# Two-layer graph kernel: a fifth gathered row tile, lists placed by TensorE and VectorE, all transposes on TensorE

## The chip, the cores and the metric

The kernel runs on one core of one Trainium2 chip. The metric is the device time of one execution in microseconds (us), lower is better. TensorE's granted clock is given by the profile as a share of 2.4 GHz.

## What is computed

Node features `x` (2048 x 512) and a weighted adjacency matrix `adj` (2048 x 2048, about 0.1% of its entries nonzero, and its diagonal) go through two layers:

```
h = relu(layernorm(x))
hq = round(min(h / act_alpha, 1) * 15)            # 4-bit steps
wq = round(clip((w - mean(w)) / std(w) / wgt_alpha) * 7)
s  = relu(hq @ wq, scaled)
sq = round(min(s / act_alpha2, 1) * 15)
x1 = x + (adj @ sq) * scales
h2 = relu(layernorm(x1))
out = x1 + factor @ h2      # second layer, masked attention over pairs
```

The second layer's mask keeps, for each node, those entries of `adj` that are exactly 1, and the diagonal. Where no entry is exactly 1, `factor` is the identity, and `out = x1 + h2`. The kernel computes this, counts along the way whether an entry of 1 (or another exception) occurs, and has a general path behind a flag, which isn't taken with these inputs.

## The kernel before, in words

There are T = 16 row tiles of 128 nodes and D = 512 features. `adj` arrives transposed in chunks of 2048 columns a partition, 1 MB each. To keep float32 accuracy a chunk is split in two parts: `hi` is its float16 form (ScalarE, lines 519 to 533), `lo` the difference (`raw - hi`, VectorE or GpSimd), and TensorE multiplies `hi` with `sup_h` and `lo` with `sup`. `sup` and `sup_h` are the same 16 tiles of quantised support values in two types.

**First stage.** Step j of 18 makes support tile j-1 and adds support tile j-2 into the four row tiles 0 to 3. The chain of one tile j: VectorE's statistics (`stats`, `normalise`; pairs of tiles, `first_ln`), GpSimd's centre, root and product (lines 779 to 786), ScalarE's `round_h` (552), the transpose, VectorE's `bound_hT` (1044), TensorE's `support` (1351), ScalarE's `relu_sup` (562), VectorE's `quantise_sup` (1057: `sup_h`, then `sup`), and TensorE's `aggregate_first` (1368), which also wants piece j of `hi` and `lo` (a piece is a quarter of a chunk, `split_piece` 519). Tiles below TURN = 6 are transposed by TensorE, the others by a DMA on SP's queue (457 to 462) into `h_iT`. `lo` pieces 0 and 10 to 19 are GpSimd's (`POOL_LO`, 72; `lo_of_piece`, 751), 1 to 9 VectorE's (1062). GpSimd begins a piece when its `hi` is there.

**Gathered tiles.** Row tiles 9, 11, 13, 15 (`SPARSE`) are not multiplied densely. Their chunks are loaded in halves (`load_half` 365, from ScalarE's queue, line 629), and VectorE finds with a maximum over each block of 128 which columns have an entry in the row tile (`flag_half` 1069). `list_values` (1076) turns this into node numbers, TensorE transposes them (`list_members` 1385), and six rounds of `find` (1091) pack up to 48 members into each of 32 lists. `find_places` (1097) adds offsets; SP writes the lists to memory and reads them back turned (`turn_lists`, 429), so that `at_sb` holds an address a partition. GpSimd then issues indirect DMAs: three blocks of 128 rows of `adj_g` (`gather_rows` 818) and three of stored support rows (`gather_sup` 829) for each tile, with a root for the second normalisation behind each set (lines 847 to 859). ScalarE's `split_high` and `widen` and VectorE's `split_rest` prepare the parts; `aggregate_picked` (1399) is 8 matmuls instead of 32.

**Second stage.** TensorE takes row tiles 4 to 15 in order (1479). Each dense one needs `hi` (`split_hi`, 528) and `lo` (`split_lo` 1113, VectorE) of its chunk, in two buffers (`PARTS` = 2). VectorE's order is written out by hand, lines 1248 to 1335: `list_values`, `split_lo(5)`, `take_members`, the finds, `find_places`, and then `residual(t)` (1256: x1, its statistics and variance, when TensorE is done with tile t), `split_lo`, `split_rest`, `result(t)` (1118) in turn; a tile is stored by SP when its result is there. ScalarE's order (650 to 687) mixes `split_hi`, `screen_ones` (the look for entries of 1 in each dense chunk), `relu2`, `split_high` and `widen`. The last tile is done in two halves (`last_residual`, `last_result`).

Each engine runs its instructions in order, and waits on semaphores stand ahead of the instruction.

## Time and profile before

| | us |
|---|---|
| three executions, median (lowest, highest) | 138.81 (137.13, 142.38) |
| the profiled execution | 136.78 |
| its span, first to last instruction | 135.0 |
| TensorE matmuls busy | 116.1 |
| VectorE busy | 114.0 |
| ScalarE busy | 96.2 |
| GpSimd busy | 70.1 |

The profiled execution's time is 1.8 us more than its span. Busy times overlap; a matmul is shown with its modelled length, so starts of following instructions tell more than durations. The mean granted clock is 0.987 of 2.4 GHz.

### The profile page before, as it was taken

The numbers are of one execution on the slowest core, as the hardware profiler recorded it, in microseconds if no ns is written. First come the engines' busy times: TensorE is split into PE (matmuls) and PEld (weight loads), VectorE is DVE, ScalarE is ACT, GpSimd is POOL, SyncE is SP. The second block draws the span as 40 slices with busy tenths as digits, with TensorE's granted clock in tenths as the row PEclk, the third lists the DMA queues.
The fourth block names the chain that finished last, engine by engine and source line by source line (L and its number), as shares of the span: only waits on it lengthen the run. The fifth ranks groups of instructions, "written<-read, shape, count | busy, mean of one in ns | idle before, by whom it ended". The sixth has DMA issues, their size and how long they took to land.

```text
span 135.0 us, 1932 instructions
## 1 busy us (share of the span) xinstructions
PE 116.1 (86%) x558; PEld 70.0 (52%) x558; DVE 114.0 (84%) x249; ACT 96.2 (71%) x145; POOL 70.1 (52%) x104
## 2 busy tenths in 40 slices
PE   0299999978997699979999999999999999999700
PEld 0296445534644265534565757484755757648500
DVE  0789999858987996986899999999949999999990
ACT  3668787776749979754999997989807889936200
POOL 2454634233850853993000067997797897880120
PEclk9999999999999999999999999999999999999995
DMA  4999999999499999999787199813825333426413
GB/s 150 323 428 393 402 419 385 324 211 223 92 300 343 196 249 286 314 388 415 238 308 318 9 319 387 345 57 121 300 68 168 123 107 131 136 78 233 158 64 106
DMA packets 18288, 32.45 MB, mean 240 GB/s; under 512 B 7841, under 2 KB 10658, under 8 KB 16738
## 3 DMA queue, kind: packets, MB, share of 16 engines
q1 hardware_dynamic: 15730, 24.29, 54.6%
q10 hardware_dynamic: 1584, 5.64, 13.0%
q0 software_dynamic: 960, 2.36, 6.1%
q8 instruction: 6, 0.10, 0.3%
q14 instruction: 8, 0.07, 0.2%
HBM read 24.66 MB, written 6.30 MB: 229 GB/s over the span
## 4 chain that ended last, share of the span: by engine, by line
DVE 26%; issue 21%; POOL 18%; DMA 11%; PE 10%; ACT 4%; DVEq 0%; ACTq 0%; POOLq 0%
POOL narrow L836 7%; DMA raw<-adj_t 6%; DVE st L1015 5%; PE acc L1361 5%; POOL raw L824 5%; POOL rs L743 4%; DVE ring L1122 4%; DVE x_sb L1260 4%; DMA h_iT<-h_i 3%; PE acc L1379 2%; PE acc L1374 2%; DVE most L1072 2%; DVE lo L1115 2%; ACT z_sup L567 2%; DVE sup_h L1059 2%
## 5 line engine op out<-in xcount | busy, mean ns | idle before, releaser
L1441 PE MATMUL acc<-sup,lo 128*128 128x512 f32 x128 | 32.0, 402 | 0.0
L1435 PE MATMUL acc<-sup_h,hi 128*128 128x512 f16 x128 | 29.0, 380 | 0.0
L1441 PEld LDWEIGHTS acc<-sup,lo 128*128 128x128 f32 x128 | 24.0, 188 | 5.7
L540 ACT ACTIVATE junk<-raw,below 128x2048 uint8<-128x2048 f32 x12 | 23.9, 1993 | 0.4
L824 POOL DMA_INDIRECT raw<-adj_g,at_sb x12 | 11.9, 993 | 19.4 <-DMA at_sb<-at_d 16.4
L1379 PE MATMUL acc<-sup,lo 128*128 128x512 f32 x64 | 21.6, 449 | 0.3 <-DVE sup L1060 0.3
L1435 PEld LDWEIGHTS acc<-sup_h,hi 128*128 128x128 f16 x128 | 11.9, 98 | 15.4 <-issue 2.2
L1015 DVE BATCH_NORM_STATS2 st<-x_sb 128x6 f32<-128x512 f32 x29 | 19.4, 685 | 0.4
L1361 PE MATMUL acc<-w_q,h_qT 128*128 128x512 bf16 x64 | 16.4, 381 | 3.3 <-DVE h_qT L1055 3.2
L836 POOL DMA_INDIRECT narrow<-sup_d,at_sb x12 | 17.0, 1417 | 3.7 <-issue 3.7
L1374 PE MATMUL acc<-sup_h,hi 128*128 128x512 f16 x64 | 17.1, 380 | 1.6 <-DVE sup_h L1059 1.6
L743 POOL TENSOR_TENSOR rs<-ve,minus_half 128x2 f32<-128x2 f32 (+2 forms) x16 | 14.2, 891 | 6.4 <-DVE ve L1025 6.1
L1115 DVE TENSOR_TENSOR lo<-raw,hi 128x2048 fp32r<-128x2048 f32 x7 | 16.0, 2282 | 1.8 <-ACT hi L532 1.8
L532 ACT ACTIVATE hi<-raw 128x2048 f16<-128x2048 f32 x7 | 13.3, 1906 | 5.3 <-PE acc L1379 3.4
L755 POOL TENSOR_TENSOR lo<-raw,hi 128x512 fp32r<-128x512 f32 x11 | 12.9, 1186 | 6.1 <-ACT hi L525 6.0
L567 ACT ACTIVATE z_sup<-acc,cn 128x512 int16<-128x512 f32 x16 | 10.9, 681 | 6.8 <-PE acc L1361 6.8
L1379 PEld LDWEIGHTS acc<-sup,lo 128*128 128x128 f32 x64 | 11.9, 189 | 4.5 <-DVE sup L1060 0.9
L559 ACT ACTIVATE h_i<-x_sb,nb,rs 128x512 int16<-128x512 f32 x14 | 11.1, 806 | 3.5 <-POOL nb L786 3.5
L589 ACT ACTIVATE ring<-x_sb,mv 128x512 f32<-128x512 f32 x15 | 10.0, 710 | 3.7 <-DVE ve L1025 2.7
L525 ACT ACTIVATE hi<-raw 128x512 f16<-128x512 f32 x20 | 12.3, 617 | 0.0
L1122 DVE SCALAR_TENSOR_TENSOR ring<-ring,rs,x_sb 128x512 f32<-128x512 f32 x15 | 10.6, 749 | 2.0 <-POOL rs L743 2.0
L583 ACT ACTIVATE wide<-narrow 128x1536 fp32r<-128x1536 f16 x4 | 6.0, 1488 | 7.5 <-DMA narrow<-sup_d,at_sb 7.5
(117 smaller groups left out, 154.5 us busy)
## 6 DMA issues: line engine op xcount, KB each, us to landing
raw<-adj_t SPq DMA_DIRECT2D x11, 1024.0 KB, 5.1
raw<-adj_t ACTq DMA_DIRECT2D x8, 512.0 KB, 5.6
out<-ring SPq DMA_DIRECT2D x15, 256.0 KB
x_sb<-x SPq DMA_DIRECT2D x3, 1024.0 KB, 14.0
sup_d<-sup_h SPq DMA_DIRECT2D x4, 512.0 KB
w_sb<-weight SPq DMA_DIRECT2D x4, 258.0 KB, 4.1
raw<-adj_t ACTq DMA_DIRECT2D x1, 1024.0 KB, 5.6
x_sb<-x SPq DMA_DIRECT2D x1, 512.0 KB, 5.7
```

The source lines that it names most:

```text
L540: nc.scalar.activation(junk[:, :], raw[:, k % RAW, :], ACT.Relu, bias=below[:, :], accum_out=screen[:, k:k + 1]).then_inc(screened, 1)
L743: nc.gpsimd.tensor_tensor(rs[:, a:a + m], ve[:, a:a + m], minus_half[:, 0:m], ALU.pow).then_inc(r_ready, 1)
L824: nc.gpsimd.indirect_dma_start(picked(n)[:, j * P:(j + 1) * P], None, adj_g, bass.IndirectOffsetOnAxis(ap=at_sb[:, 0, n * BLOCKS + j:n * B ...
L836: nc.gpsimd.indirect_dma_start(narrow[:, n, j * D:(j + 1) * D], None, sup_d, bass.IndirectOffsetOnAxis(ap=at_sb[:, 1, n * BLOCKS + j:n * B ...
L1015: return nc.vector.bn_stats(st[:, t, :], x_sb[:, t, :])
L1115: nc.vector.tensor_tensor(lo[:, k % PARTS, :], raw[:, k % RAW, :], hi[:, k % PARTS, :], ALU.subtract).then_inc(lo_ready, 1)
L1122: nc.vector.scalar_tensor_tensor(ring[:, t % RING, :], ring[:, t % RING, :], rs[:, t:t + 1], x_sb[:, t, :], ALU.mult, ALU.subtract).then_i ...
L1361: ins = nc.tensor.matmul(ps_S[j % 2][:, :], h_qT[:, j % 2, k * P:(k + 1) * P], w_q[:, k, :], start=(k == 0), stop=(k == KD - 1))
L1374: nc.tensor.matmul(acc[t][:, :], part(hi, k % PARTS, at), sup_h[:, j, :], start=(j == 0), stop=False)
L1379: ins = nc.tensor.matmul(acc[t][:, :], part(lo, k % PARTS, at), sup[:, j, :], start=False, stop=(j == T - 1))
L1435: nc.tensor.matmul(bank[:, cols], part(hi, k % PARTS, j), sup_h[:, j, cols], start=(j == 0), stop=False)
L1441: ins = nc.tensor.matmul(bank[:, cols], part(lo, k % PARTS, j), sup[:, j, cols], start=False, stop=(j == T - 1))
```

## The change

It does five things.

- Row tile 14 becomes a gathered one. `flag_half` has ten halves, loads of halves begin at step 9, and each buffer that held four sets is used again for the fifth (`TAKEN` = 4): its own block is loaded by SP ahead of `store(6)`, and GpSimd waits with it until row tile 9 is done.
- The lists are no longer turned through memory. Five small matmuls spread the 40 lists over the partitions (`spread_lists`, in row tile 5 between its first and second parts), and VectorE picks and offsets the places (`list_offsets`, `place_lists`). GpSimd prepares the constants for this in its blocks `a == 10` and `a == 12`.
- All sixteen tiles are transposed by TensorE; `bound_hT` reads PSUM always.
- GpSimd's `lo` pieces now begin at piece 8 and each waits until the support tile of the same number is written. Pieces 8 and 9 stand in the block `a == 12`, behind the constants of the output. The `lo` part of row tile 5 goes from VectorE to GpSimd, as four pieces. TensorE waits for both tiles piece by piece.
- VectorE's subtractions for `lo` and `rest` are written as `scalar_tensor_tensor` with a factor of 1. Its order in the second stage and ScalarE's are adapted, and the list transposes move up into the first part of row tile 4.

The diff, cut to what the text speaks of:

```diff
-SPARSE = (9, 11, 13, 15)
+SPARSE = (9, 11, 13, 14, 15)
...
-    TURN = 6
-    AHEAD, FURTHER = 8, 12
+    AHEAD = 8
...
-    WIDE = 2
-    POOL_LO = [0] + list(range(10, 4 * (GT + 1)))
+    WIDE, TAKEN = 2, 4
+    POOL_LO = [0] + list(range(8, 4 * (GT + 1)))
...
-        second_roots = [(0, GT), (4, 4), (8, 2), (10, 2)] + [(t, 1) for t in range(12, T)]
+        second_roots = [(0, GT), (4, 3), (7, 1), (8, 2), (10, 2)] + [(t, 1) for t in range(12, T)]
...
+            elif k == GT + 1:
+                eng.wait_ge(lo_five, 4)
             else:
-                eng.wait_ge(lo_ready, k - GT)
-
-        def base_at(i):
-
-            return base[:, 1 + S + i:2 + S + i]
+                eng.wait_ge(lo_ready, k - GT - 1)
...
-            def turn_lists():
-
-                sp.wait_ge(found_ready, 2)
-                sp.dma_start(at_d.rearrange("y (q s) -> q y s", s=PICKED), found_at[0:S * LISTS, :, :]).then_inc(at_out, 16)
-                sp.wait_ge(at_out, 16)
-                for y in range(2):
-                    sp.dma_start(at_sb[:, y, :].rearrange("p (n j) -> p n j", j=BLOCKS),
-                                 at_d[y].rearrange("(n p j) -> p n j", n=S, j=BLOCKS)).then_inc(at_in, 16)
...
-            for j in range(TURN, T):
-                wait_h(sp, j)
-                if j >= TURN + SLOTS:
-
-                    wait_hT(sp, j - SLOTS)
-                sp.dma_start_transpose(h_iT[:, j % SLOTS, :, :], h_i[:, j % SLOTS, :]).then_inc(h_turned[j % SLOTS], 16)
-                if j == 11:
-
-                    load_adj(GT)
...
+                if t == 6:
+                    load_own(4)
...
-                if SLOTS <= j < SLOTS + TURN:
+                if j >= SLOTS:
                     act.wait_ge(hqT_in_psum, j - SLOTS + 1)
-                elif j >= SLOTS + TURN:
-                    act.wait_ge(h_turned[j % SLOTS], 16 * ((j - SLOTS - TURN) // SLOTS + 1))
...
-                elif 11 <= j < 15:
-                    load_half(act, j - 7)
-
-                for t in (j + 1, j + 2, j + 3):
-                    if t < T and t == j + (1 if t < AHEAD else 2 if t < FURTHER else 3):
+                elif 9 <= j < 15:
+                    load_half(act, j - 5)
...
+                for t in (j + 1, j + 2):
+                    if t < T and (t < AHEAD and t == j + 1 or t >= AHEAD and t == j + 2):
...
+                if j in (8, 12):
+                    k = 3 if j == 8 else GT
+                    act.dma_start(raw[:, k, :], adj_t[k]).then_inc(adj_in[k], 16)
...
+                    pool.wait_ge(wq_ready, KD)
+                    nc.gpsimd.memset(steps[:, 0, :], float(SPAN + 1)).then_inc(steps_zero, 1)
+                    nc.gpsimd.memset(steps[:, 1, :], float(SPAN)).then_inc(steps_zero, 1)
+                    nc.gpsimd.iota(list_base[:, 2:2 + S], pattern=[[LISTS * (SPAN + 1), S]], base=0, channel_multiplier=0,
+                                   allow_small_or_imprecise_dtypes=True).then_inc(steps_ready, 1)
+                    nc.gpsimd.memset(spread[0:S * LISTS, :, :], 0.0).then_inc(spread_zero, 1)
+                    pool.wait_ge(steps_zero, 2)
+                    nc.gpsimd.affine_select(out=steps[:, :, :], in_=steps[:, :, :], compare_op=ALU.is_ge, fill=0.0, base=-DEEP,
+                                            pattern=[[0, 2], [-DEEP, LISTS - 1]], channel_multiplier=1).then_inc(steps_ready, 1)
+                if a == 12:
+                    pool.wait_ge(spread_zero, 1)
+                    by_list = spread[0:S * LISTS, :, :].rearrange("q n (l u) -> q n l u", u=DEEP)
+                    nc.gpsimd.affine_select(out=by_list, in_=by_list, compare_op=ALU.not_equal, fill=1.0, base=0,
+                                            pattern=[[-LISTS, S], [-1, LISTS], [0, DEEP]], channel_multiplier=1).then_inc(spread_ready, 1)
+                    nc.gpsimd.tensor_tensor(cc(C_OUT0), cc(C_RSC), scs(S_SCALE), ALU.mult).then_inc(const_part, 1)
+                    pool.wait_ge(const_part, 3)
+                    nc.gpsimd.tensor_scalar(cc(C_OUT), cc(C_OUT0), 1.0 / ACT_LEVELS, scs(S_AA2), ALU.mult,
+                                            ALU.mult).then_inc(const_out, 1)
+                    nc.gpsimd.tensor_scalar(cc(C_NEG), cc(C_OUT0), -1.0 / ACT_LEVELS, scs(S_AA2), ALU.mult,
+                                            ALU.mult).then_inc(const_out, 1)
+                    for p in [p for p in POOL_LO if GT < p < 10]:
+                        pool.wait_ge(sup_ready, p + 1)
+                        lo_of_piece(p)
...
+            for q in range(4):
+                wait_hi(pool, GT + 1)
+                cols = slice(q * PIECE, (q + 1) * PIECE)
+                nc.gpsimd.tensor_tensor(lo[:, (GT + 1) % PARTS, cols], raw[:, (GT + 1) % RAW, cols],
+                                        hi[:, (GT + 1) % PARTS, cols], ALU.subtract).then_inc(lo_five, 1)
...
-            gather_rows(0)
-            gather_sup(0)
-            second_root(0)
-            gather_rows(1)
-            gather_sup(1)
-            second_root(1)
-            gather_rows(2)
-            gather_sup(2)
-            second_root(2)
-            gather_rows(3)
-            gather_sup(3)
-            for n in range(3, len(second_roots) - 1):
+            for n in range(S):
+                gather_rows(n)
+                gather_sup(n)
+                second_root(n)
...
-                if j < TURN:
-                    dve.wait_ge(hqT_in_psum, j + 1)
-                    turned = psT_i[j % 2]
-                else:
-                    dve.wait_ge(h_turned[j % SLOTS], 16 * ((j - TURN) // SLOTS + 1))
-                    turned = h_iT[:, j % SLOTS, :, :].rearrange("p k i -> p (k i)")
+                dve.wait_ge(hqT_in_psum, j + 1)
                 if j >= 2:
                     dve.wait_ge(sup_in_psum, j - 1)
-                nc.vector.tensor_scalar(h_qT[:, j % 2, :], turned, 0.0, ACT_LEVELS, ALU.max, ALU.min).then_inc(hqT_bounded, 1)
+                nc.vector.tensor_scalar(h_qT[:, j % 2, :], psT_i[j % 2], 0.0, ACT_LEVELS, ALU.max, ALU.min).then_inc(hqT_bounded, 1)
...
-                nc.vector.tensor_tensor(lo[:, k % PARTS, cols], raw[:, k % RAW, cols],
-                                        hi[:, k % PARTS, cols], ALU.subtract).then_inc(lo_piece, 1)
+                nc.vector.scalar_tensor_tensor(lo[:, k % PARTS, cols], raw[:, k % RAW, cols], 1.0,
+                                               hi[:, k % PARTS, cols], ALU.mult, ALU.subtract).then_inc(lo_piece, 1)
...
+                if r == PICKED // 8 - 1:
+                    nc.vector.tensor_copy(found_16[rows, :], found[rows, :]).then_inc(found_ready, 1)
                 chain(nc.vector.match_replace(members[rows, :], found[rows, cols], members[rows, :], 0.0))
-
-            def find_places():
-
-                rows = slice(0, S * LISTS)
-                dve.wait_ge(base_ready, 1 + 2 * S)
-                nc.vector.tensor_scalar(found_at[rows, 0, :], found[rows, :], base[rows, 0:1], None,
-                                        ALU.add).then_inc(found_ready, 1)
-                nc.vector.tensor_scalar(found_at[rows, 1, :], found[rows, :], base_at(S - 1)[rows, :], None,
-                                        ALU.add).then_inc(found_ready, 1)
-                nc.vector.tensor_reduce(beyond[rows, 1:2], members[rows, :], AX_X, ALU.max).then_inc(beyond_ready, 1)
...
+            def list_offsets():
+                nc.vector.tensor_reduce(turn[:, :], ident.rearrange("p (l u) -> p u l", u=DEEP), AX_X,
+                                        ALU.add).then_inc(offsets_ready, 1)
+                dve.wait_ge(steps_ready, 2)
+                chain(nc.vector.tensor_reduce(list_base[:, 0:2], steps[:, :, :], AX_X, ALU.add))
+                nc.vector.tensor_scalar(list_base[:, 2:2 + S], list_base[:, 2:2 + S], list_base[:, 0:1], None,
+                                        ALU.add).then_inc(offsets_ready, 1)
+            def place_lists():
+                dve.wait_ge(offsets_ready, 2)
+                dve.wait_ge(lists_spread, 1)
+                chain(nc.vector.tensor_tensor(of_turn[:, :, :],
+                                              acc[7][:, 0:S * PICKED].rearrange("p (k u) -> p k u", u=DEEP),
+                                              turn[:, :].unsqueeze(1).to_broadcast([P, S * BLOCKS, DEEP]), ALU.mult))
+                chain(nc.vector.tensor_reduce(placed[:, :], of_turn[:, :, :], AX_X, ALU.add))
+                nc.vector.tensor_tensor(at_sb[:, 0, :].rearrange("p (n j) -> p n j", j=BLOCKS),
+                                        placed.rearrange("p (n j) -> p n j", j=BLOCKS),
+                                        list_base[:, 2:2 + S].unsqueeze(2).to_broadcast([P, S, BLOCKS]),
+                                        ALU.add).then_inc(at_ready, 1)
+                nc.vector.tensor_scalar(at_sb[:, 1, :], placed[:, :], list_base[:, 1:2], None, ALU.add).then_inc(at_ready, 1)
...
-            lo_of_piece(8)
-            flag_half(0)
+            flag_half(1)
+            list_offsets()
             stats(14)
             bound_hT(10)
             quantise_sup(9)
-            lo_of_piece(9)
             normalise(first_no(15), stats(15))
-            flag_half(1)
+            flag_half(2)
             for j in range(11, T + 2):
                 if j < T:
                     bound_hT(j)
                 if j <= T:
                     quantise_sup(j - 1)
-                if j <= T - 1:
-                    flag_half(j - 9)
-                elif j == T:
-                    flag_half(7)
+                flag_half(j - 8)
             list_values()
-            split_lo(5)
             take_members()
             for r in range(PICKED // 8):
                 find(r)
-            find_places()
+            place_lists()
...
             residual(10)
+            split_rest(2)
             residual(11)
             result(8)
-            split_rest(2)
-            split_lo(ordinal(14))
+            result(9)
+            split_rest(3)
             residual(12)
+            count_row()
             residual(13)
-            split_rest(3)
-            result(9)
+            split_rest(4)
             result(10)
             result(11)
-            count_row()
+            residual(14)
             result(12)
+            last_residual(T - 1)
             result(13)
-            residual(14)
-            last_residual(T - 1)
             result(14)
...
+            def spread_lists():
+                pe.wait_ge(found_ready, 1)
+                pe.wait_ge(spread_ready, 1)
+                pe.wait_ge(z_ready, T)
+                rows = slice(0, S * LISTS)
+                for n in range(S):
+                    ins = nc.tensor.matmul(acc[7][:, n * PICKED:(n + 1) * PICKED], spread[rows, n, :], found_16[rows, :],
+                                           start=True, stop=True)
+                ins.then_inc(lists_spread, 1)
...
+                if t == 7:
+                    pe.wait_ge(at_ready, 2)
...
+                        if t == GT and j == 6:
+                            list_members()
+                    if k > GT + 1:
+                        wait_lo(pe, k)
+                    if t == GT + 1:
+                        spread_lists()
                     for j in range(T):
+                        if k == GT and j % 4 == 0:
+                            wait_lo_piece(pe, 4 * GT + j // 4)
+                        if k == GT + 1 and j % 4 == 0:
+                            pe.wait_ge(lo_five, j // 4 + 1)
...
-                if j < TURN:
+                if j < T:
```

## Rows read from the trace of the kernel before

**Rows 1.** Busy time by stretch, all engines; the last columns are PEclk, DMA share, GB/s
```profile
12.00:62.46 50.46, 45.36 (x213) 23.61 (x211) 43.45 (x101) 36.93 (x75) 27.21 (x49) 1.00 1.02 303
62.46:127.40 64.94, 64.94 (x301) 41.03 (x300) 59.26 (x115) 50.96 (x56) 36.01 (x30) 1.00 0.56 198
```

**Rows 2.** Timeline of TensorE: start, us, engine, line, operation, tiles, count, [idle before]
```profile
22.42 1.04 PE L1361 MATMUL acc<-w_q,h_qT 128*128 128x512 bf16 x4
...
24.18 0.40 PE L1347 MATMUL acc<-ident,h_i 128*128 128x128 bf16 x4
...
25.32 1.04 PE L1361 MATMUL acc<-w_q,h_qT 128*128 128x512 bf16 x4
...
41.38 1.04 PE L1361 MATMUL acc<-w_q,h_qT 128*128 128x512 bf16 x4 [1.02 <-DVE h_qT L1055]
...
56.31 1.04 PE L1361 MATMUL acc<-w_q,h_qT 128*128 128x512 bf16 x4
...
62.46 3.63 PE L1435 MATMUL acc<-sup_h,hi 128*128 128x512 f16 x16
...
84.25 3.63 PE L1435 MATMUL acc<-sup_h,hi 128*128 128x512 f16 x16
...
98.49 0.39 PE L1409 MATMUL acc<-sup_h,high 128*128 128x512 f16 x1
...
100.29 3.63 PE L1435 MATMUL acc<-sup_h,hi 128*128 128x512 f16 x16
```

**Rows 3.** Timeline of VectorE in the first stage
```profile
24.62 0.42 DVE L1055 TENSOR_SCALAR h_qT<-acc 128x512 bf16<-128x512 int16 x1
...
25.16 0.42 DVE L1060 TENSOR_SCALAR sup<-z_sup 128x512 fp32r<-128x512 int16 x1
...
38.02 1.21 DVE L1072 TENSOR_REDUCE most<-raw 128x8 f32<-128x1024 f32 x1
...
42.57 0.69 DVE L1015 BATCH_NORM_STATS2 st<-x_sb 128x6 f32<-128x512 f32 x1
...
45.30 1.14 DVE L1059 TENSOR_SCALAR sup_h<-z_sup 128x512 f16<-128x512 int16 x1 [0.18 <-ACT z_sup L567]
```

**Rows 4.** Timeline of GpSimd in the first stage
```profile
1.18 0.29 POOL L720 TENSOR_SCALAR_AFFINE_SELECT ident<-ident 128x128 bf16<-128x128 bf16 x1
...
43.89 0.23 POOL L728 TENSOR_SCALAR nm<-mv 128x2 f32<-128x2 f32 x1 [4.53 <-DVE ve L1030]
...
45.13 1.15 POOL L755 TENSOR_TENSOR lo<-raw,hi 128x512 fp32r<-128x512 f32 x1
...
61.90 0.26 POOL L815 TENSOR_SCALAR cn<-cn,w_sb 128x1 f32<-128x1 f32 x1
```

**Rows 5.** Timeline of VectorE in the second stage and the tail
```profile
73.80 2.27 DVE L1115 TENSOR_TENSOR lo<-raw,hi 128x2048 fp32r<-128x2048 f32 x1
...
83.41 2.28 DVE L1115 TENSOR_TENSOR lo<-raw,hi 128x2048 fp32r<-128x2048 f32 x1
...
91.41 2.76 DVE L1122 SCALAR_TENSOR_TENSOR ring<-ring,rs,x_sb 128x512 f32<-128x512 f32 x4
94.09 0.68 DVE L1110 TENSOR_TENSOR rest<-raw,high 128x512 fp32r<-128x512 f32 x1
...
100.76 1.48 DVE L1122 SCALAR_TENSOR_TENSOR ring<-ring,rs,x_sb 128x512 f32<-128x512 f32 x2 [1.99 <-POOL rs L743]
...
129.49 0.70 DVE L1122 SCALAR_TENSOR_TENSOR ring<-ring,rs,x_sb 128x512 f32<-128x512 f32 x1
```

**Rows 6.** Timeline of GpSimd in the second stage
```profile
78.52 1.24 POOL L824 DMA_INDIRECT raw<-adj_g,at_sb  x1 [16.35 <-DMA at_sb<-at_d]
...
83.83 2.68 POOL L836 DMA_INDIRECT narrow<-sup_d,at_sb  x1 [0.30 <-issue]
...
92.12 0.95 POOL L824 DMA_INDIRECT raw<-adj_g,at_sb  x1 [0.30 <-issue]
```

**Rows 7.** Landing times of the eight half loads, line 370
```profile
DMA to landing us min/median/max: 4.2/5.6/8.7
```

129 lines of the change are left out of this document (64 added, 65 removed).

## Prediction

> **What bounds the kernel now.** I read the page's busy shares first, then the busy time by stretches, then the timelines of TensorE, VectorE and GpSimd side by side. From 62.46 to 127.40 us TensorE is busy for all of the 64.94 us, and VectorE for 59.26 of them; before that, from 12 to 62.46, TensorE lacks 5.1 us [rows 1]. So there are three stages: a first one (the support products with the aggregation of four row tiles) in which four engines hand pieces to each other, a second in which TensorE and VectorE are both nearly full, and a tail of 7.6 us that VectorE, a root on GpSimd and the store fill. The timeline of TensorE gives the clockwork: with a transpose in it a step of the first stage takes 25.32 - 22.42 = 2.90 us; three dense row tiles, and 0.4 for the list transposes in the first, take 84.25 - 62.46 = 21.8, so one takes 7.12; a gathered one 100.29 - 98.49 = 1.80; support(10) stands at 41.38, support(15) at 56.31, and the second stage begins at 62.46 [rows 2]. The granted clock is 1.00 in both stages, that is 2.4 GHz. I call the start of the second stage P0, the start of support(j) S(j), and the start of bound_hT(j) B(j); S(5) is the row at 25.32, and B(5) the one at 24.62 [rows 2, 3].
>
> **The change, first stage.** The ten DMA transposes go; their rows' transposes move to TensorE. At 2.90 a step instead of the measured course, S(15) would be 25.32 + 10 x 2.90 = 54.3, 2.0 before the old one. VectorE has to keep up. bound_hT, now always out of PSUM, has a pitch of 0.34 (0.42, less the 0.08 by which neighbours overlap in this trace), and from its start to the end of both writes of sup it is 25.16 + 0.42 - 24.62 = 0.96 [rows 3]. A flag_half took 1.21, pitch 1.13 [rows 3]; a normalise is its statistics (0.69, pitch 0.61 [rows 3]) and two short dependent operations, together 1.05. Two more halves are flagged, and the first comes a step earlier. The step of bound_hT(8) holds 0.34 + 0.62 (sup) + 0.60 (lo) + 1.13 + 1.05 = 3.7, the next 3.3 with list_offsets (four small reductions and sums; I take 0.6, bounds 0.3 and 1.2), the third 3.15. VectorE alone would thus cost S(15) about 1.4: 55.7.
>
> The pacing costs more, in two places.
>
> First, piece 8. VectorE did it at once; now GpSimd does it inside its block `a == 12`, behind the centre, root and product of normalise(13) (nm at 43.89, done when the next operation starts at 45.13: 1.3 with the hand-over), an affine_select of 640 elements and the three constants (the last of them the row at 61.90; operations of 0.26 to 0.37, in turn and with their gaps 1.2) [rows 4]. The trace has no such affine_select; the nearest row is the one of 128 elements, 0.29 [rows 4], so 0.3 from below, five times that, 1.4, from above; I take 0.7, since part of the 0.29 is start-up. In time: S(7) = 25.32 + 5.80 = 31.1; B(8) = S(7) + 2.2 (22.42 to 24.62) = 33.3; normalise(13) ends 3.7 later, 37.0; nb 38.4; the block (0.7 + 1.2 and a hand-over) 40.4; piece 8 takes 1.15 [rows 4]: 41.6. TensorE has S(9) at 37.5 and wants piece 8 after support (0.88) and two matmuls, at 38.8. It waits 2.8 us. Two second-part matmuls (0.5, half of what four take, 1.04), then transposes to bound_hT 24.62 - 24.18 = 0.44 [rows 2, 3]: B(10) is 42.6, S(10) 43.1. Before, S(10) was 41.38.
>
> Second, a loop. From then on GpSimd may begin piece p only when sup(p) is written, TensorE needs piece p before transposes(p+2), and bound_hT(p+2) needs those. One turn: 0.96 (bound and sup) + 0.09 (to GpSimd) + 1.15 (piece) + 0.06 + 0.5 (two matmuls) + 0.44 = 3.2, against 2.90. The five turns from B(10) to B(15) end at 42.6 + 16.0 = 58.6; S(15) is 59.1. Then support 0.88 (1.04 less the overlap), relu_sup 0.75, sup 0.62, piece 15 1.25, four matmuls 1.04: P0 = 63.7, 1.2 later than before.
>
> What it gives back: sup_h took 1.14 instead of 0.29 at 45.30, beside GpSimd's piece at 45.13 [rows 3, 4]; with pieces that start behind sup that stops. These gains lie in VectorE's time, which the loop leaves idle anyway, so I count them at nothing. They would be worth up to 0.85 a step if the loop weren't there.
>
> ScalarE loses nothing: round_h needs no transposed slot from the DMA; its new waits (load_half behind a flag) end within 0.2 us of its own course. Removing the DMA transposes frees queues; adj(4) is issued some 8 us later than now, adj(5) some 5 us earlier, and I leave both at nothing, up to 1 us from above.
>
> **The lists.** split_lo(5) (2.2 on VectorE) goes to GpSimd as four pieces of 1.15, which lie from about 67.3 to 72; TensorE asks for them after the first half of tile 5, near 74.5, so this is hidden. The six find rounds follow the list transposes directly and are over by 73. But spread_lists stands behind tile 5's first half on TensorE: P0 + 7.5 (tile 4 with the transposes) + 3.3 + 0.4 = 74.9, then place_lists, four small dependent operations, 1.1 (bounds 0.7 and 1.8, from small reductions at 0.2 to 0.4 in this trace). VectorE stands in its queue behind this wait and begins split_lo(6) at P0 + 12.3 = 76.0, not at 73.80 [rows 5]. So the freed 2.2 of split_lo(5) is given back as idle time. The two DMA turns of the lists go; GpSimd starts gathering at 76.4 instead of 78.52 [rows 6].
>
> **The second stage.** TensorE drops a dense tile for a gathered one: 7.12 - 1.80 = 5.3 less. That is only worth what VectorE lets through. VectorE's queue from split_lo(6) at 73.80 to result(14) at 129.49 is 55.7, with 2.0 idle [rows 5]: 53.7 of work. Off: split_lo(14), 2.2. On: split_rest(4), 0.68 - 0.08 = 0.6 [rows 5]; result(13), now ahead of result(14), 0.7; ten subtractions written as scalar_tensor_tensor, whose pitch is 2.76/4 = 0.69 against that 0.60 [rows 5], some 0.08 each, 0.8. That makes 53.6, plus 0.6 idle before residual(12), which waits for TensorE at P0 + 54.2. Result(14) starts at 76.0 + 54.2 = 130.2; from there to the end it was 5.5 [rows 5]. Span: 135.7; the last root, which VectorE waited on, is now hidden by result(13), and I take 0.1 off: 135.6.
>
> The gathers must keep up. An issue has a pitch of 0.95 + 0.30, six of them 7.5, with root and gap 9; but root 1 waits for residual(6), so the fifth set's last issue ends near 119.6, and its rows are wide 4.3 us later. VectorE wants tile 15 at 127.4, which is met with 2.3 us in hand. This supposes unstretched issues. The row at 83.83 took 2.68 beside a tensor_tensor at 83.41, the one at 92.12 took 0.95 beside four scalar_tensor_tensor at 91.41 [rows 5, 6]: the new opcode should free GpSimd. The Trainium skill says otherwise (SBUF — State Buffer, "Who interferes with whom"): a tensor_tensor takes only the pair's read interface and so does not hold up descriptor generation, while any VectorE operation with two SBUF inputs is in conflict with a GpSimd operation that reads SBUF. The trace disagrees with the first half; if the page were right, the swap of opcode would free nothing and the sum would be that of the second rival.
>
> **The sum.** 135.0 + 1.2 (P0) + 1.0 (VectorE's start, counted from P0: 12.3 against 11.3) - 1.5 (its queue: 54.2 against 55.7) - 0.1 (the last root): 135.6, 0.6 more than before, +0.4%. The profiled execution took 136.78 for its span of 135.0; this gives 137.4. The three runs shown lie 0.35 to 5.6 above that execution, their median 2.0; I name the middle of that: 138.4.
>
> **Rivals.** *The pacing costs nothing* (faster). If GpSimd's block is shorter and the loop has slack, VectorE's 1.4 decides: S(15) 55.7, P0 = 55.7 + 0.88 + 3.6 = 60.2, and everything after moves by 3.5: span 132.1, -2.1%. For it: TensorE ran gapless at 2.90 with the same four engines in turn, and the port conflicts go. Against: the sum above needs three of its terms to be wrong by half. *The gathers end last* (slower). If the issues stay stretched by 2.68 - 0.95 = 1.7 at each of the four split_lo in that window, the fifth set ends at 126.5, 4.6 past the point (121.9) from which it decides: 140.2, +3.9%. For it: each long row of before; against: 92.12. *TensorE stops at the list transposes.* They now stand 1.55 us into tile 4, and the tenth half, issued near 55, must have landed by 63.7. The old halves took 4.2 to 8.7 us to land [rows 7]. If it lands 2 us later, everything moves by 2: 137.6, +1.9%. Against: the queues are free of transposes.
>
> **How the numbers follow.** Forecast 0.52, first rival 0.20, second 0.15, third 0.13. A measurement tells about 2% from no change: faster needs a span below 132.3, slower one above 137.7. Faster takes three quarters of the first rival and 0.01 of the forecast: 0.16. Slower takes the second rival, and 0.05 of the third and of a longer block: 0.20. Within 2%: 0.64. The range, in the terms of 138.4, goes from the first rival (132.1 + 2.8 = 134.9) to 142.0, just short of the second.
>
> **What would show it.** Right: TensorE idle near 39 to 41.5 on GpSimd's piece 8; supports 3.2 apart afterwards, each second-part matmul released by GpSimd; P0 at 63 to 64.5; VectorE idle 2 to 3 us ahead of place_lists; DMA issues all near 0.95; VectorE gapless to the end but for 0.6. Wrong: supports 2.9 apart up to support(15), P0 at or before 62, or wide(4) as the last releaser of TensorE.

## Result, and the profile after

The changed kernel takes 145.51 us (median; 143.87 to 146.64) against 137.17 us: ratio 1.062, 95% interval 1.055 to 1.070. The profiled execution took 144.59 us for a span of 142.6. The prediction said 138.4 and 134.9 to 142.0, so the result lies outside its range, on the side of the second rival. Some executions of either kernel are 1 to 5% slower than the rest: the ratios here and below are taken from the others, the medians from all.

Busy time by stretch, columns as in [rows 1]: first stage, then second stage.
```profile
12.00:65.64 53.64, 48.92 (x252) 24.63 (x253) 43.08 (x106) 37.86 (x75) 24.92 (x47) 1.00 0.82 303
65.64:134.60 68.96, 62.97 (x282) 38.97 (x281) 57.93 (x118) 49.34 (x55) 52.14 (x45) 0.94 0.47 158
```
The first stage ends 3.2 us later than in [rows 1]. The second has 2.0 us less of TensorE in it (62.97 against 64.94; the stretch ends with TensorE's last matmul, and 6.0 us of it are waits of TensorE) and is 4.0 us longer, while GpSimd's busy time went from 36.0 to 52.1. TensorE is no longer full there, and its clock is no longer 1.00.

Timeline of TensorE in the kernel after.
```profile
38.20 1.04 PE L1374 MATMUL acc<-w_q,h_qT 128*128 128x512 bf16 x4 [0.51 <-DVE h_qT L1053]
...
42.51 0.70 PE L1392 MATMUL acc<-sup,lo 128*128 128x512 f32 x2 [2.84 <-POOL lo L750]
...
44.20 1.04 PE L1374 MATMUL acc<-w_q,h_qT 128*128 128x512 bf16 x4
...
60.82 1.04 PE L1374 MATMUL acc<-w_q,h_qT 128*128 128x512 bf16 x4
...
65.64 1.69 PE L1461 MATMUL acc<-sup_h,hi 128*128 128x512 f16 x7
...
127.17 0.40 PE L1433 MATMUL acc<-sup_h,high 128*128 128x256 f16 x1 [2.60 <-ACT high L568]
130.20 0.82 PE L1436 MATMUL acc<-narrow,high 128*128 128x256 f16 x3 [2.63 <-DMA narrow<-sup_d,at_sb]
...
131.71 1.01 PE L1442 MATMUL acc<-wide,rest 128*128 128x256 f32 x3 [0.48 <-ACT wide L575]
```
The stall on piece 8 is there (2.84 us), the five supports behind it stand 3.32 apart ((60.82 - 44.20) / 5), P0 is 65.64 against 62.46 [rows 2]. The last tile then waits three times, for the fifth set's rows, its supports and their wide form.

Timeline of GpSimd in the kernel after, first stage and gathers.
```profile
39.20 1.02 POOL L804 TENSOR_SCALAR_AFFINE_SELECT spread<-spread 40x640 bf16<-40x640 bf16 x1
...
41.21 1.16 POOL L750 TENSOR_TENSOR lo<-raw,hi 128x512 fp32r<-128x512 f32 x1
44.54 1.15 POOL L750 TENSOR_TENSOR lo<-raw,hi 128x512 fp32r<-128x512 f32 x1 [2.17 <-DVE sup L1058]
...
78.57 3.01 POOL L834 DMA_INDIRECT raw<-adj_g,at_sb  x1 [5.12 <-DVE at_sb L1120]
...
87.88 3.11 POOL L738 TENSOR_TENSOR rs<-ve,minus_half 128x4 f32<-128x4 f32 x1
...
96.46 0.95 POOL L846 DMA_INDIRECT narrow<-sup_d,at_sb  x1 [0.30 <-issue]
...
115.01 1.38 POOL L834 DMA_INDIRECT raw<-adj_g,at_sb  x1 [0.30 <-issue]
...
127.40 0.95 POOL L846 DMA_INDIRECT narrow<-sup_d,at_sb  x1 [0.30 <-issue]
```
Timeline of VectorE over the same time.
```profile
77.06 0.41 DVE L1112 TENSOR_TENSOR of_turn<-acc,turn 128x240 f32<-128x240 f32 x1 [2.71 <-PE acc L1413]
...
78.17 2.28 DVE L1130 SCALAR_TENSOR_TENSOR lo<-raw,hi 128x2048 fp32r<-128x2048 f32 x1
...
114.89 0.68 DVE L1125 SCALAR_TENSOR_TENSOR rest<-raw,high 128x512 fp32r<-128x512 f32 x1
...
121.01 1.46 DVE L1137 SCALAR_TENSOR_TENSOR ring<-ring,rs,x_sb 128x512 f32<-128x512 f32 x2 [3.64 <-issue]
```
From the first issue to the end of the last are 49.8 us, 10 a set where the prediction had 9. Long issues and a long root stand beside scalar_tensor_tensor subtractions: 3.01 us beside the row at 78.17, the root 3.11, further ones of 2.41, 2.97 and 2.30. This is what the new opcode was to end; compare 2.68 in [rows 6]. The kernel before has three more such issues and a root, which its rows don't show:
```profile
87.79 2.81 POOL L743 TENSOR_TENSOR rs<-ve,minus_half 128x4 f32<-128x4 f32 x1
...
97.16 2.43 POOL L836 DMA_INDIRECT narrow<-sup_d,at_sb  x1 [0.30 <-issue]
...
107.17 2.27 POOL L836 DMA_INDIRECT narrow<-sup_d,at_sb  x1 [0.30 <-issue]
...
115.94 1.90 POOL L836 DMA_INDIRECT narrow<-sup_d,at_sb  x1 [0.30 <-issue]
```
Each of them begins while VectorE runs a subtraction of 2048 columns (those at 87.41, 96.48, 106.34 and 114.73, 2.28 us each). VectorE also waits 3.64 us ahead of result(8).

### The profile page after: what moved, and what is told of

It is laid out like the page before. It is cut to its first block, busy times and chain, and to the rows that moved or that the text cites. A ratio compares the mean times of both kernels' runs of the same rounds, so it can differ in the third digit from the quotient of the medians.

```text
span 142.6 us, 2015 instructions
## 1 busy us (share of the span) xinstructions
PE 117.0 (82%) x579; PEld 68.3 (48%) x579; DVE 111.7 (78%) x254; ACT 94.6 (66%) x143; POOL 83.3 (58%) x115
## 4 chain that ended last, share of the span: by engine, by line
POOL 29%; PE 28%; DVE 18%; issue 12%; DMA 2%; ACT 2%; DVEq 0%; POOLq 0%
POOL raw L834 11%; POOL narrow L846 8%; PE acc L1392 6%; PE acc L1374 6%; PE acc L1461 5%; PE acc L1387 4%; DVE st L1018 4%; POOL rs L738 4%; POOL lo L750 4%; PE acc L1474 3%; DVE x_sb L1271 2%; DMA narrow<-sup_d,at_sb 2%; DVE most L1070 2%; DVE lo L1130 2%; PE acc L1360 1%
## 5 line engine op out<-in xcount | busy, mean ns | idle before, releaser
L834 POOL DMA_INDIRECT raw<-adj_g,at_sb x15 | 20.4, 1359 | 8.9 <-DVE at_sb L1120 5.1
L1461 PE MATMUL acc<-sup_h,hi 128*128 128x512 f16 x112 | 25.6, 380 | 0.0
L750 POOL TENSOR_TENSOR lo<-raw,hi 128x512 fp32r<-128x512 f32 x13 | 14.9, 1159 | 14.6 <-DVE sup L1058 12.7
L1474 PEld LDWEIGHTS acc<-sup,lo 128*128 128x128 f32 x112 | 21.0, 188 | 5.0
L534 ACT ACTIVATE junk<-raw,below 128x2048 uint8<-128x2048 f32 x11 | 21.9, 1991 | 0.3
L1387 PE MATMUL acc<-sup_h,hi 128*128 128x512 f16 x64 | 18.7, 380 | 0.3 <-DVE sup_h L1057 0.3
L559 ACT ACTIVATE z_sup<-acc,cn 128x512 int16<-128x512 f32 x16 | 10.9, 684 | 10.1 <-PE acc L1374 10.1
L1461 PEld LDWEIGHTS acc<-sup_h,hi 128*128 128x128 f16 x112 | 10.3, 98 | 13.3 <-issue 1.9
L1392 PEld LDWEIGHTS acc<-sup,lo 128*128 128x128 f32 x64 | 11.3, 189 | 11.1 <-issue 8.3
L738 POOL TENSOR_TENSOR rs<-ve,minus_half 128x2 f32<-128x2 f32 (+3 forms) x17 | 15.1, 888 | 2.4 <-DVE ve L1028 2.1
L526 ACT ACTIVATE hi<-raw 128x2048 f16<-128x2048 f32 x6 | 11.4, 1905 | 5.7 <-PE acc L1474 3.6
L1053 DVE TENSOR_SCALAR h_qT<-acc 128x512 bf16<-128x512 int16 x15 | 6.3, 423 | 9.2 <-PE acc L1360 9.1
L519 ACT ACTIVATE hi<-raw 128x512 f16<-128x512 f32 x20 | 12.3, 616 | 0.0
L1070 DVE TENSOR_REDUCE most<-raw 128x8 f32<-128x1024 f32 x10 | 12.0, 1210 | 0.0
```

The lines of the kernel that those rows point to most:

```text
L534: nc.scalar.activation(junk[:, :], raw[:, k % RAW, :], ACT.Relu, bias=below[:, :], accum_out=screen[:, k:k + 1]).then_inc(screened, 1)
L738: nc.gpsimd.tensor_tensor(rs[:, a:a + m], ve[:, a:a + m], minus_half[:, 0:m], ALU.pow).then_inc(r_ready, 1)
L750: nc.gpsimd.tensor_tensor(lo[:, k % PARTS, cols], raw[:, k % RAW, cols], hi[:, k % PARTS, cols], ALU.subtract).then_inc(lo_by_pool, 1)
L834: nc.gpsimd.indirect_dma_start(picked(n)[:, j * P:(j + 1) * P], None, adj_g, bass.IndirectOffsetOnAxis(ap=at_sb[:, 0, n * BLOCKS + j:n * B ...
L1070: nc.vector.tensor_reduce(most[:, n // 2, n % 2 * T // 2:(n % 2 + 1) * T // 2], half_place(n).rearrange("p (k i) -> p k i", i=P), AX_X, AL ...
L1387: nc.tensor.matmul(acc[t][:, :], part(hi, k % PARTS, at), sup_h[:, j, :], start=(j == 0), stop=False)
```

## The experiments

In all tables and texts P0 is the start of the second stage, "rest" the time from P0 to the end of the span, ratios are to before. All figures but time and ratio come from the one profiled execution of each. A ratio compares with executions of before from the same round, whose medians went from 135.73 to 137.65 us, so rows are better compared by ratio than by time. "Once" is a single execution, without a ratio.

| run | time us | ratio, 95% | P0 | rest |
|---|---|---|---|---|
| before | 137.17 | | 62.5 | 72.5 |
| after | 145.51 | 1.062 | 65.6 | 77.0 |
| e1_nopace | 144.35 | 1.0665 [1.0616, 1.0714] | 64.2 | 76.8 |
| e2_dve89 | 142.86 | 1.0524 [1.0472, 1.0576] | 64.3 | 76.6 |
| e3_both | 142.25 | 1.0462 [1.0403, 1.0521] | 63.0 | 77.6 |
| e4_four | 145.46 | 1.0727 [1.0632, 1.0822] | 65.5 | 76.0 |
| e5_four_roots | 144.66 | 1.0615 [1.0490, 1.0739] | 65.6 | 75.5 |
| e6_early_spread | 142.09 | 1.0374 [1.0306, 1.0442] | 66.7 | 74.6 |
| e7_turns_alone | 136.57 | 0.9951 [0.9893, 1.0009] | 61.3 | 72.8 |
| e8_no_split | 145.85, once | | 67.0 | 77.0 |
| e9_four_tail | 141.95 | 1.0453 [1.0403, 1.0504] | 67.1 | 73.1 |
| e10_four_best | 136.75 | 1.0044 [1.0007, 1.0080] | 62.2 | 72.7 |
| e11_five_repaired | 142.26 | 1.0458 [1.0402, 1.0514] | 63.3 | 77.4 |
| e12_pointer | 144.92, once | | 65.8 | 77.2 |
| e13_quarters | 143.45, once | | 66.9 | 74.6 |
| e14_scratch | 146.54, once | | 67.0 | 77.7 |
| e15_opcode | 145.64 | 1.0704 [1.0479, 1.0929] | 65.6 | 77.4 |
| e16_five_quarters | 138.20 | 1.0177 [1.0081, 1.0273] | 64.9 | 72.4 |
| e17_five_paced | 138.94 | see below | 63.3 | 70.6 |
| e18_turns_quarters | 136.52 | 1.0041 [1.0007, 1.0074] | 61.1 | 72.7 |

In e6, e8, e9, e13 and e14 P0 is some 1 us later than their edits make it, because the granted clock fell in the first stage (last section).

**First stage: the pacing, and pieces 8 and 9 (e1, e2, e3), the turns (e7).**
```
e1: -                 pool.wait_ge(sup_ready, p + 1)          (and min(p + 1, T))
e2: - POOL_LO = [0] + list(range(8, 4 * (GT + 1)))
    + POOL_LO = [0] + list(range(10, 4 * (GT + 1)))           (8 and 9: lo_of_piece on VectorE)
e3: both
e7: before, with TURN = 16, and adj_in[GT] loaded by ScalarE in turn 12
```


> The changed kernel, with GpSimd's waits on sup ahead of its lo pieces taken away (pieces 8 and 9 stay behind the block a == 12). Loop theory: the 3.32 us step between support(10) and support(15) in the changed kernel is the turn bound_hT, sup, GpSimd's piece, TensorE, transposes; without the wait the steps fall to 2.9 to 3.0, and the second stage starts near 63.5 instead of 65.64; the stall of 2.84 us ahead of piece 8 stays; the end moves by about the same 2 us, 142.6 to 140.6 of span. Rival (the pacing pays for itself): pieces again collide with sup_h and sup on the shared port, and the second stage starts at 65 or later, no gain.

> The changed kernel with pieces 8 and 9 back on VectorE, pacing from piece 10 on. Theory: the 2.84 us wait of TensorE on piece 8 goes, VectorE pays two times 0.6; support(10) comes 2.5 us earlier (41.7 instead of 44.20), the steps behind it stay 3.3, and start of the second stage and end move by 2.5 us (65.64 to 63.1, span 142.6 to 140.1). Rival: VectorE is late there anyhow (its step holds 3.8 us with the piece), and the gain is under 1 us.

> Both edits: no pacing and pieces 8 and 9 on VectorE. Theory: gains add up, second stage from 61.0 to 61.5, span 138. If the rest of the loss lies in the gathers (theory two), then the stretch from the start of the second stage to the end stays at 77 us, 4.5 longer than before's 72.5, although the first stage is now shorter than before's. Rival: once the first stage is short, the gathers start earlier and the rest shrinks too, and the kernel reaches before's time.

> Edit: before, with all transposes on TensorE (and the load of chunk 4 issued by ScalarE in turn 12), nothing else. Theory (a turn of the first loop grows by four transposes, 10 turns of about 0.3 us each at most, of which the waits for the DMA transposes give part back): support(15) at 57.0 to 58.5 (before 56.31), start of the second stage 62.8 to 64.5 (62.46), the rest unchanged, time 0.5 to 2 us above before, ratio 1.003 to 1.015. Rival (the DMA transposes cost TensorE more in waits than its own transposes take): ratio 0.985 to 1.0. Rival (the whole of the 3.2 us comes from the transposes and not from GpSimd's pieces): start of the second stage at 65.5, ratio 1.022.

TensorE in e3_both, then in e7_turns_alone.
```profile
62.95 1.69 PE L1461 MATMUL acc<-sup_h,hi 128*128 128x512 f16 x7
```
```profile
61.32 3.63 PE L1436 MATMUL acc<-sup_h,hi 128*128 128x512 f16 x16
```
Without the pacing P0 comes 1.5 us earlier (the stall on piece 8 stays, 2.83 us); without pieces 8 and 9 on GpSimd, 1.3; without both, 2.7: they add. All three are less than was expected (P0 near 63.5, at 63.1, and at 61.0 to 61.5). In e2 the stall goes, and two waits for VectorE's h_qT come in its place, 0.75 and 0.67 us, the second theory of its expectation in part. In time only e3 is clear of after: 1.046 with an interval up to 1.052, where after's begins at 1.055. The turns alone move P0 not back but forward, by 1.1 us, against the loss that was expected. Up to P0 TensorE is busy for 2.55 us more than in before (47.91 against 45.36 from 12 us on) and idle for 3.7 less (1.4 against 5.1), so the other theory, that the DMA transposes had cost TensorE more in waits, held. But support(15) stands where it stood, at 56.34 against 56.31: what is gained shows behind it, where this wait of before is gone:
```profile
60.13 1.04 PE L1374 MATMUL acc<-sup_h,hi 128*128 128x512 f16 x4 [0.99 <-DVE sup_h L1059]
```
(e7 also loads chunk 4 from another queue, and no run takes that apart.) What is left between 61.3 and 63.0 should be the earlier and more numerous flags, list_offsets and GpSimd's block; no run parts these. In e3 the gathers still end last, and the rest of the time stays at 77.6.

**Fifth tile, roots and VectorE's order at the end (e4, e5, e9).**
```
e4: - SPARSE = (9, 11, 13, 14, 15)
    + SPARSE = (9, 11, 13, 15)                    (tile 14 dense)
e5: e4 with + second_roots = [(0, GT), (4, 4), (8, 2), (10, 2)] + ...
e9: e5 with   result(10) result(11) count_row() result(12) result(13) residual(14) last_residual result(14)
     in place of  ... residual(14) result(12) last_residual result(13) result(14)
     (and split_rest(3) behind residual(13) directly, count_row() later)
```


> The changed kernel with four gathered tiles (9, 11, 13, 15), row tile 14 dense again; all else of the change stays. Gather theory: in the changed kernel the fifth set is issued by GpSimd at 128.4 and its rows are wide at 131.7, 10 us after TensorE is otherwise ready; with four sets the last tile isn't late, TensorE keeps its clock to the end, and VectorE sets the end: second stage to end 72 to 73.5 us, span 138 to 139, faster than the changed kernel by 2 to 3% although TensorE does 5.3 us more. Rival: the fifth tile is worth its 5.3 us of TensorE and the loss is elsewhere: then this one is slower than the changed kernel.

> Edit: the four-tile version of the run before it (four gathered tiles, tile 14 dense, the rest as after), with the table of second roots put back to (0,4), (4,4), (8,2), (10,2), as in before. Theory (VectorE's 3.65 us idle before result(8) is the root of tiles 8 and 9, which in the new table stands behind the issues of the fourth set instead of the third): that idle time goes, VectorE and with it the ring of outputs and the residuals run 3.6 us ahead, the stretch from the start of the second stage to the end of the span falls from 76.0 to about 72.5 (before: 72.5), time about 142.0. Rival (the roots are only where VectorE happens to wait; TensorE or the landing of the fourth set sets the end): the idle time goes, the end stays within 1 us of 145.5.

> Edit: the four-tile version with the roots as in before, and VectorE's order at the end as in before too (result(12) and result(13) ahead of residual(14), count_row behind result(11)) instead of result(12) between residual(14) and the last residuals, and result(13) behind them. Theory (in the four-tile version TensorE runs as long as in before, P0 + 65.3 against P0 + 65.0, and what is lost lies behind its last matmul, 10.2 us to the end of the span against 7.6: the two results and their stores that the new order puts there): from the last matmul to the end of the span 7.6 to 8 us, span about 138.7, time 142.0, ratio 1.035 to 1.04. Rival (the order only moves work about, and the stores or TensorE's clock at the end make the difference): under 0.7 us gained.

VectorE behind the last residual, in e5_four_roots and in e9_four_tail.
```profile
133.62 1.37 DVE L1135 SCALAR_TENSOR_TENSOR ring<-ring,rs,x_sb 128x512 f32<-128x512 f32 x2
134.90 0.48 DVE L1141 TENSOR_SCALAR ring<-x_sb,mv 128x512 f32<-128x512 f32 x1
```
```profile
134.46 0.71 DVE L1135 SCALAR_TENSOR_TENSOR ring<-ring,rs,x_sb 128x512 f32<-128x512 f32 x1
135.08 0.48 DVE L1141 TENSOR_SCALAR ring<-x_sb,mv 128x512 f32<-128x512 f32 x1
```
My expectation for e4 fell: with four gathered tiles the rest stays at 76.0. So did that for e5: VectorE's 3.65 us ahead of result(8) went, and 0.5 us came of it. TensorE works in e5 as long as in before (last matmul P0 + 65.3 against P0 + 65.0), but from there to the end are 10.2 us against 7.6. e9 moves result(12) and result(13) back ahead of residual(14): the 10.2 become 7.8, the ratio goes from 1.062 to 1.045. So a four-tile version loses 2.4 us to the new order at the end, hardly anything to the roots. In the five-tile kernel the wait for the last set stands in the same place, and no run parts the two.

**The lists (e6, e10).**
```
e6:                   nc.tensor.matmul(bank[:, cols], part(hi, k % PARTS, j), ...)
    +                 if t == GT + 1 and j == 2:
    +                     spread_lists()
```


> Edit: after, with TensorE's five matmuls that spread the lists moved from behind the first parts of tile 5 (76.66) to behind its fourth first part (about 74.0). Theory (with five sets the gathers' last issue, 128.35, sets the end, so that whatever brings the first issue forward brings the end forward): place_lists starts at 74.4 instead of 77.06, the first issue at about 76 instead of 78.57, the last ends at about 125.8, the end comes 2.6 us earlier: about 142.9, ratio to before about 1.043. Rival (the tail is bound by VectorE's idle time before result(8) and by TensorE): under 1 us gained. If VectorE's subtractions now fall on more issues, between 1 and 2.5 us.

> Edit: the last one, with pieces 8 and 9 back on VectorE, no waits for the support ahead of GpSimd's pieces, the halves flagged and loaded at the places that they have in before (list_offsets in turn 13), and the lists spread behind the fourth first part of tile 5. What is left of the change: all transposes on TensorE, the lists spread by TensorE and VectorE, split 5 on GpSimd, the new opcode, the finer waits in the first tiles. Theory (each repair gives back what its own run gave, and the rest of the change costs nothing): start of the second stage at 61.3 to 62.3 (the turns alone gave 61.32), TensorE's last matmul 65.3 later, 7.6 to the end: span 134.2 to 135.3, time 136.5 to 138, ratio 0.99 to 1.005. Rival (starting the gathers some 5 us sooner than before does takes VectorE's 1.99 us wait for the root away and brings the end forward): ratio 0.98. Rival (a part not looked at yet, split 5 on GpSimd or list_offsets, costs): ratio above 1.015.

The spreading behind the fourth first part starts the gathers at P0 + 10.1 instead of P0 + 12.9, and the rest falls from 77.0 to 74.6. It is the first edit of the second stage to bring the end of the five-tile kernel forward, and by nearly all of its 2.8. With four tiles the same head start is worth hardly anything: e10 joins all repairs, its rest is 72.7 against 73.1 in e9, and its ratio 1.004. There TensorE works from 62.17 to the end without a pause and sets the end.

**What holds GpSimd's issues (e8, e12, e13, e14, e15).**
```
after: scalar_tensor_tensor(lo, raw, 1.0, hi, mult, subtract)
e8:    scalar_tensor_tensor(lo, raw, 1.0, raw, mult, subtract)
e12:   scalar_tensor_tensor(lo, raw, ones[:, 0:1], hi, mult, subtract)
e13:   as after, cut into four of 512 columns
e14:   as e13, written to a scratch tile in f32
e15:   tensor_tensor(lo, raw, hi, subtract)
```


> Edit: after, with VectorE's second parts computed as raw*1.0 - raw in one scalar_tensor_tensor (both operands f32 from raw, the f16 first part not read). This leaves the low part of the adjacency out of the sums on VectorE's share. Theory A (GpSimd's issues are held while VectorE reads the f16 first part as its second operand): the issues beside the subtractions take 0.95 each, the gathers' last issue ends about 8 us earlier, about 120, and the end comes forward until VectorE's idle time before result(8) binds. Theory B (they are held by the output in fp32r or by the immediate scalar, not by the f16 operand): the issues at the start of each subtraction take 2.3 to 3.1 us, as in after, and nothing moves. Theory C (they are held by any VectorE operation of this length with two operands): as B here, and the four results in a row, which held nothing, speak against it.

> Edit: after, with the immediate 1.0 in VectorE's subtractions replaced by a pointer to a column of ones, so that they have the operand kinds of the results in the ring, which held up no issue. Theory A (the scalar's kind decides): the issues beside the subtractions take 0.95, the gathers' last issue ends about 8 us earlier. Theory B (it is the output in fp32r, or the place of the operands): they take 2.3 to 3.1 as in after. The f16 operand is already ruled out.

> Edit: after, with each of VectorE's subtractions of 128x2048 in the second stage cut into four of 128x512, back to back. Theory (the issue waits for the end of the one instruction that runs when it comes, plus 0.82): no issue takes more than 0.68 + 0.82 = 1.5, the gathers' last issue ends 5 to 6 us earlier, about 123, and the end comes forward by some 4 us, for 5 x 0.5 us more of VectorE. Rival (four instructions back to back hold the issue as one does, since the next has started before GpSimd gets its turn): the issues take up to 3 us as before and the last ends at about 128.5.

> Edit: as the run before, but each of the four writes plain f32 to a scratch tile in place of the second part in fp32r, each after a wait for the one before. This leaves the low part of the later dense tiles out of the sums. Theory (the output in fp32r is what holds the issues, as the results in the ring, f32, held none): the issues beside these take 0.95, those beside the rests, still fp32r, up to 1.5. Rival (the type of the output is nothing; in the ring it was the order of arrival): issues beside the f32 subtractions are held as long as in the run before.

> Edit: after, with VectorE's subtractions as tensor_tensor again, as in before. Theory (the opcode changes nothing, since it holds the issues all the same): ratio to before within 0.5% of that of after, 1.062, the stretched issues 2.3 to 3.1 us. Rival (what the prediction supposed, that the new opcode frees issues at other places): the last issue ends later than 128.35 by 2 us or more, and the time is 147.

The first issue of the gathers on GpSimd's timeline in e8_no_split (both inputs f32, and one tile), e12_pointer and e15_opcode, and then from VectorE's timeline of e15_opcode the subtraction beside it:
```profile
79.97 3.01 POOL L834 DMA_INDIRECT raw<-adj_g,at_sb  x1 [5.12 <-DVE at_sb L1120]
```
```profile
78.70 3.07 POOL L834 DMA_INDIRECT raw<-adj_g,at_sb  x1 [5.09 <-DVE at_sb L1120]
```
```profile
78.57 3.01 POOL L834 DMA_INDIRECT raw<-adj_g,at_sb  x1 [5.12 <-DVE at_sb L1120]
```
```profile
78.17 2.28 DVE L1130 TENSOR_TENSOR lo<-raw,hi 128x2048 fp32r<-128x2048 f32 x1
```
The f16 operand, the kind of the scalar and the opcode change nothing. In e15 every stretched issue has the length that it has in after, to 0.01 us (3.01, 2.41, 2.97, 2.30, 1.38), and the last ends at 128.34. VectorE's timeline and then GpSimd's in e13_quarters:
```profile
79.42 2.49 DVE L1132 SCALAR_TENSOR_TENSOR lo<-raw,hi 128x512 fp32r<-128x512 f32 x4
...
97.67 2.74 DVE L1140 SCALAR_TENSOR_TENSOR ring<-ring,rs,x_sb 128x512 f32<-128x512 f32 x4
```
```profile
79.82 1.41 POOL L834 DMA_INDIRECT raw<-adj_g,at_sb  x1 [5.09 <-DVE at_sb L1120]
...
97.82 1.34 POOL L738 TENSOR_TENSOR rs<-ve,minus_half 128x3 f32<-128x3 f32 x1 [0.99 <-DVE ve L1028]
```
And both in e14_scratch, whose output is f32:
```profile
79.55 2.86 DVE L1133 SCALAR_TENSOR_TENSOR scratch<-raw,hi 128x512 f32<-128x512 f32 x4
```
```profile
79.95 1.41 POOL L835 DMA_INDIRECT raw<-adj_g,at_sb  x1 [5.09 <-DVE at_sb L1121]
```
So an issue waits for the end of the one instruction of VectorE that runs when it comes, and ends a little later: in after 0.82 behind the rest of the row at 114.89 (115.01 + 1.38 against 114.89 + 0.68), 1.13 behind the subtraction at 78.17, the others between. In quarters no issue takes more than 1.43 us, and none of the roots on the way more than 1.34. Output type and opcode have no part in it: the results in the ring hold GpSimd too (the root at 97.82 took 1.34, in after 0.89). They only are short and came at another time. The five sets take 44.8 us instead of 49.8, to the end of their last issue, and the rest falls by 2.4, for 0.2 us more of VectorE per subtraction. That is half of the 5.0. TensorE and VectorE at the end of e13:
```profile
126.61 0.28 PE L1436 MATMUL acc<-sup_h,high 128*128 128x256 f16 x1 [1.69 <-ACT high L568]
...
128.38 0.58 PE L1442 MATMUL acc<-sup,rest 128*128 128x256 f32 x1 [1.16 <-DVE rest L1125]
...
130.71 0.84 PE L1445 MATMUL acc<-wide,rest 128*128 128x256 f32 x3
```
```profile
133.15 0.47 DVE L1285 SCALAR_TENSOR_TENSOR x_sb<-acc,cn,x_sb 128x256 f32<-128x256 f32 x1
```
Its last matmul ends at P0 + 64.7 instead of P0 + 69.0, 4.4 us earlier, but 9.9 us come behind it, in after 7.9. VectorE begins the second half of the last residual 1.6 us after that matmul (131.55), where in after it had to wait for it. From here on VectorE's queue sets the end; the place of the last results, worth 2.4 us with four tiles, may be part of it. e14 confirms only that f32 is held too; its waits between the quarters cost VectorE time and its rest is no measure.

**The fifth tile, repaired (e11, e16, e17), and the last version (e18).**
```
e11: after + e3 + e5's roots + e6
e16: e11 + e13, split_lo(6) behind residual(0, GT), roots (0,4) (4,3) (7,3) (10,2),
     result(10) and result(11) ahead of split_rest(4), result(13) ahead of the last residuals
e17: e16 with after's roots, (4,3) and (7,1) between rows and supports of sets 2 and 3, (10,2) inside set 4,
     result(10) and result(11) ahead of residual(12), relu2(11) ahead of split_high(3)
e18: e7 + quarters
```


> Edit: after with all five tiles, pieces 8 and 9 on VectorE, no waits for the support ahead of GpSimd's pieces, the roots as (0,4), (4,4), (8,2), (10,2), and the lists spread behind the fourth first part of tile 5. Theory (the gathers' last issue sets the end; it comes about 60 us behind the start of the second stage): start of the second stage at 63.0, last issue ends at 122.5, 14.2 us of tail behind it: span 136.7, time about 139, ratio 1.015 to 1.02. Rival (with the gathers 6 us sooner VectorE or TensorE bind as in the four-tile versions, and a fifth tile saves TensorE 5.4 us): ratio 1.00 or below. Rival (the later place of VectorE's last results costs 2.6 us as well): ratio 1.03.

> Edit: the repaired five-tile version with four more changes: subtractions of VectorE in quarters, split_lo(6) behind the first residuals, roots (0,4), (4,3), (7,3), (10,2), so that none waits for a later variance, and result(12) and result(13) ahead of the last residuals. Theory (GpSimd's stretched issues and waits, some 11 us over five sets, are what keeps the fifth tile from paying): start of the second stage at 63.0, first issue at 73.1, about 9.3 us a set, last issue ends at 119.5, tile 15 starts on TensorE at 123.5 instead of 127.7, span 133 to 135, ratio 0.985 to 1.005. Rival (quarters hold GpSimd as long, or VectorE's 2.5 us more become the bound): span 138 or more, ratio above 1.025.

> Edit: the last five-tile version with the roots as in after's table, but (4,3) and (7,1) issued between the rows and the supports of sets 2 and 3, (8,2) behind set 3 and (10,2) inside set 4, so that each finds its variance ready; result(10) and result(11) ahead of residual(12), and ScalarE's relu2(11) ahead of split_high(3). Theory (with five sets neither held nor waiting, TensorE's 5.4 us less are left over): last issue of the gathers ends 54 to 55 us behind the start of the second stage (59.0 in the last run, 62.7 in after), from that start to the end of the span 69 to 70 us (72.3 in the last run, 72.5 in before, 77.0 in after), time 133.5 to 136, ratio 0.975 to 0.99. Rival (VectorE, with 2.5 us more of quarters and as many results, is the bound by now): 71.5 to 72.5, ratio 1.00 to 1.01. Rival (the landing of the rows of the last set, which goes over a slot that TensorE must have read, is the bound): high(4) is late, TensorE waits over 2 us ahead of tile 15.

> Edit: before, with all transposes on TensorE, and each of VectorE's subtractions of 128x2048 cut into four of 128x512 (tensor_tensor as in before). Theory (VectorE's wait for the root of tiles 4 to 7, 1.99 us, hangs on issues and a root held up 1.7 to 2.0 us each ahead of it; in quarters they are held under 0.5): start of the second stage at 61.3, the wait goes, VectorE pays 7 x 0.22 us; from that start to the end of the span 72.0 to 72.8, time 136.0 to 137.0, ratio 0.988 to 0.998. Rival (TensorE works without a pause in the second stage, so that neither matters): ratio as the turns alone, 0.995. Rival (the tail of VectorE is the bound and the quarters cost it 1.5 us): ratio 1.005.

e11 gained nothing over e3 (a rest of 77.4 against 77.6, ratio 1.046 both, where 1.015 to 1.02 was expected): its root (4,4) waits 2.32 us for a variance and is then held for 3.01, so the last issue ends at P0 + 62.4, as late as in after (62.7). GpSimd in e16_five_quarters, two roots that still wait:
```profile
93.67 1.34 POOL L738 TENSOR_TENSOR rs<-ve,minus_half 128x3 f32<-128x3 f32 x1 [1.65 <-DVE ve L1026]
...
106.66 1.25 POOL L738 TENSOR_TENSOR rs<-ve,minus_half 128x3 f32<-128x3 f32 x1 [3.45 <-DVE ve L1026]
```
Its last issue ends at P0 + 59.1, and the rest is that of before; from e11 to e16 the ratio falls from 1.046 to 1.018, short of the 0.985 to 1.005 expected. (Its P0 of 64.9 was late ahead of the first edited instruction: support(5) stood at 27.35 already, in after at 25.52.) In e17_five_paced no root on the way to the last issue waits:
```profile
118.38 0.96 POOL L844 DMA_INDIRECT narrow<-sup_d,at_sb  x1 [0.30 <-issue]
```
```profile
121.61 0.50 PE L1444 MATMUL acc<-narrow,high 128*128 128x256 f16 x3 [0.25 <-DMA narrow<-sup_d,at_sb]
123.01 0.39 PE L1447 MATMUL acc<-sup,rest 128*128 128x256 f32 x1 [0.91 <-DVE rest L1128]
```
The last issue ends at P0 + 56.0 (a little later than the 54 to 55 expected), TensorE waits 1.2 us in the last tile instead of 5.7, and the rest is 70.6, 1.9 less than in the profiled execution of before. But the executions of e17 differ: two took 135.6 and 135.8 us at a mean granted clock of 0.98, four 138.3 to 140.1 at 0.95 to 0.96, median 138.94. Even the two lie among the executions of before that the ratios of that round would be taken from (135.2 to 137.2). No ratio can be given, that the fifth tile pays in time isn't shown, and why the executions differ is open. e18 kept P0 at 61.1 and lost VectorE's wait for the root, and still shows no gain: TensorE is without a pause from 61.06 on, the first rival of its expectation, and its rest is e7's (72.7 against 72.8). Its ratio, 1.004, is above the 0.988 to 0.998 expected. No version clearly beats the kernel before; the turns alone come nearest (0.995, interval 0.989 to 1.001).

## Why the prediction was wrong

**The first stage: right in mechanism, too small.** Predicted were a stall of 2.8 on piece 8 (2.84), S(10) at 43.1 (44.20), a turn of 3.2 (3.32), S(15) at 59.1 (60.82) and P0 at 63.7 (65.64). The terms: piece 8 starts 0.8 later (41.21 against 40.4; the affine_select took 1.02, not 0.7, inside its bounds, and VectorE's step ahead of it is late, as S(9) is, 38.20 against 37.5); from bound_hT to support the sum took 0.5, where its own rows have 25.32 - 24.62 = 0.70 [rows 2, 3], 0.2; five turns of 0.12 more, 0.6; the end from S(15) to P0 4.8 against 4.6. Together 1.8 of the 1.9 us, and each error has the same sign. e1 to e3 show that the two places named, the piece and the loop, make 2.7 us of P0. The other start of the sum, 2.90 us a step with ten more transposes on TensorE, was too fast: in e7, with no pacing, a step takes 3.09 ((56.34 - 25.42) / 10). The first rival rested on it too: it had S(15) at 55.7 and P0 at 60.2; e3, without the piece and the loop, has 57.5 and 63.0.

**The lists: right.** VectorE waited 2.71 ahead of place_lists and began split_lo(6) at P0 + 12.5, predicted 12.3. e6 shows that the wait was needless.

**The step that failed: "the new opcode should free GpSimd".** The gathers were given 2.3 us in hand on the ground of two rows, 2.68 us beside a tensor_tensor and 0.95 beside four scalar_tensor_tensor [rows 5, 6]. The difference between these was read as one of opcode. It was one of length and arrival: 2048 columns against 512. e15 undoes the opcode and changes no issue; e13 changes the length and leaves the opcode, and holds of up to 2.2 us become holds of at most 0.5. The sets, put at 9 us each, take 10 (49.8 for five), and the last issue ends at P0 + 62.7 instead of P0 + 55.9 (119.6 - 63.7). The page cited in the prediction, the Trainium skill (SBUF — State Buffer, "Who interferes with whom"), had two rules. That a tensor_tensor leaves descriptor generation alone is contradicted again: 3.01 us in e15. That any VectorE instruction with two inputs in SBUF is in conflict with a GpSimd instruction that reads SBUF agrees with all rows here, whatever the opcode. An indirect issue also reads its addresses from SBUF (`at_sb`), so the runs don't tell whether that read or the writing of descriptors is held. Of the two rules only the second leads to the second rival; by the first there would have been no holds in the kernel before.

**The forecast was then the second rival's.** It had the last issue end at P0 + 62.8 (126.5 - 63.7); it ended at P0 + 62.7. It had the end at P0 + 76.5 (140.2 - 63.7); it came at P0 + 77.0. With P0 as measured it would have said 142.1 for the span, 142.6 came. That the number came out so closely is in part luck. The rival had four holds of 1.7, 6.9 together; measured are five long issues and a root, some 9.4 over their usual 0.95 and 1.05. It had 43.2 us for the five sets without holds (76.4 to 119.6); 49.8 less 9.4 are 40.4. The two errors cancel. The rival was given a chance of 0.15 and left outside the range, though the trace of before holds four long issues and a long root, and the exemption rested on one row. Of the rest of the second stage e6, e13 and e17 show the same chain from three sides: gathers 2.8 us earlier, rest down 2.4; gathers 5.0 shorter, rest down 2.4; and with holds and waits gone (and VectorE's results moved), down 6.4.

**The holds are not the whole of it.** The forecast had the end at P0 + 71.9 (135.6 - 63.7), 5.1 us before the measured one. Quarters give back 2.4 of these in e13, and 2.7 remain. Two terms of the sum show there. VectorE was to be idle for 0.6 us; in e13 it waits 1.63 and 0.69 for TensorE (its quarters cost it another 1.0). From result(14) to the end the prediction took the 5.5 of before and priced the new place of result(13) at its own 0.7 alone; it is 6.6 us in e13 and 6.2 in after. e9 shows the old order to be worth 2.4 with four tiles. No run undoes this order alone with five tiles: e16 and e17 both have result(13) ahead of the last residual, and 7.0 and 9.1 us behind their last matmul. So the share of each term in the 2.7 is open.

**Not foreseen in the tail.** The clock. TensorE's waits of 2.60 and 2.63 us are followed by matmuls at half pace (three of 256 columns take 0.82, before 0.49), in the last four slices:
```profile
PEclk9999999999999999999999999999999999975555
```
From the last tile's first use of narrow to its last matmul are 4.5 us (130.20 to 134.66), in before 2.0, with 0.48 of it a wait: 2 us that the slow clock (1.2 GHz) took. A late last set costs its wait and these two.

VectorE's 3.64 us ahead of result(8), which look like the culprit in the trace of after, were none: without them the rest falls by 0.5 with four tiles (e5), and is 77.4 in e11 with five.

## What to carry to other kernels

When a row is long beside one instruction and short beside another, compare length and time of arrival before opcode, and test by cutting the long one: in quarters a hold of 2 us became one of under 0.5, for 0.2 us. Work that is moved to an engine whose issues are a chain (here 30 issues and five roots in one queue) must be priced by that chain end to end, with every hold and every wait of the short instructions between; taking 5 us from the engine that looks full is worth nothing while the chain ends last. And put what an engine does for the last outputs ahead of the last inputs' arrival, never behind it.

## What the runs showed of the hardware

- A GpSimd DMA issue or small root that comes while VectorE runs an instruction with two SBUF inputs waits for the end of that one instruction, not of the row of them: up to 2.2 us with 2048 columns, 0.5 with 512; f16 or f32 input (e8), immediate or pointer (e12), fp32r or f32 output (e14), tensor_tensor or scalar_tensor_tensor (e15) alike. Beside the statistics and the residuals out of PSUM, 0.69 to 0.75 us long, issues of after took 0.94 to 1.02.
- The granted clock can fall behind a wait of TensorE in the midst of the first stage. The stall on piece 8 was 2.84 us in after and 2.85 in e13; in e13 the clock fell behind it, two second-part matmuls took 1.19 instead of 0.70, and P0 came at 66.9 instead of 65.6. Of the eleven profiled kernels with this stall five show it (P0 66.7 to 67.1), the six others don't (64.2 to 65.8).
- With the ten DMA transposes of a row tile turned into four TensorE transposes each, TensorE was busy 2.55 us more and idle 3.7 less up to P0: 61.3 (e7) and 61.1 (e18) against 62.5.
